# Moving the score maxima and auxiliary rows, and laying out q and k by halves of the head

### What is the reference?

```python
qkv = x @ w_qkv + b_qkv
qkv = qkv.reshape(B, S, H, 3 * hd).transpose(0, 2, 1, 3)
q, k, v = jnp.split(qkv, 3, axis=-1)
...
q = q * cos + rotate_half(q) * sin      # rotate_half: [-upper half, lower half] of a head
k = k * cos + rotate_half(k) * sin
logits = jnp.einsum('bhqd,bhkd->bhqk', q, k) / math.sqrt(hd)
...
score = jax.nn.softmax(jnp.where(causal, logits, ...), axis=-1)
attn = jnp.einsum('bhqk,bhkd->bhqd', score, v)
...
x = _layernorm(x + attn @ w_o + b_o)
x = _layernorm(x + experts(x, token_ids, ctx))
x = _layernorm(x + shared(x) + moe(x))
```

### What does the change do?

The diff does five things. It moves the maxima to one in each of units 1 to 12. It moves the negated maxima's transposes (auxiliary rows) behind the loop over the units, with the value projection's second half behind them in most steps, and moves the products with the values of tile 2 into unit 13. It lays out q and k of a group as the lower halves of its four heads, then the upper halves, in weights, bias, tables and stacking transfers. It writes the swapped halves by two further evictions of ScalarE from PSUM, in place of VectorE's shuffle. And it moves the work on x, the output projection, the residual and the LayerNorm's moments to other units.

```diff
-        A_STEPS = "qkv" + "xxxx" + "qkv" + "qkv" + "qkv" + "oooo"
+        A_STEPS = "qkv" + "xxxx" + "qkv" + "qkv" + "qk" + "oooo" + "v"
...
-        PROJECT_UNIT = {0: (0, 0), 1: (0, 1), 2: (1, 0), 3: (1, 1), 5: (2, 0), 7: (2, 1)}
-        MAX_UNIT = (4, 4, 5, 5, 6, 6, 7, 7, 8, 9, 10, 11)
-        FILL_UNIT = 10
-        SWAP = list(range(HD // 2, HD)) + list(range(HD // 2))
+        Q_AND_K = {0: (0, 0), 1: (0, 1), 2: (1, 0), 3: (1, 1)}
+        PROJECT_UNIT = {0: Q_AND_K | {11: (2, 0), J: (2, 1)}, 1: Q_AND_K | {6: (2, 0), 8: (2, 1)},
+                        2: Q_AND_K | {11: (2, 0), J: (2, 1)}, 3: Q_AND_K | {11: (2, 0), J: (2, 1)},
+                        4: Q_AND_K | {13: (2, 0), J: (2, 1)}}
+        MAX_UNIT = (1, 2, 3, 4, 5, 6, 7, 8, 9, 10, 11, 12)
+        X_UNIT = {9: 0, 11: 1, 13: 2, 14: 3}
+        OUT_UNIT = {5: 0, 7: 1, 9: 2, 11: 3}
...
-                src, q, k = rope[h * HD:(h + 1) * HD, s % 2], qstack[s % 2], kstack[s % 2]
-                for dst, r, c, part in ((k, 0, 1, 1), (q, 0, 0, 1), (k, 1, 1, 0), (q, 1, 0, 1), (k, 2, 1, 1), (q, 2, 0, 0)):
-                    sp.dma_start(dst[r * HD:(r + 1) * HD, h, :].bitcast(F32), src[:, c, part, :]).then_inc(stacked[s % 2][h], 16)
+                both = qkstack[s % 2]
+                for half in range(2):
+                    at = (half * GH + h) * HH
+                    src = rope[at:at + HH, s % 2].rearrange("p c a s -> p (c a) s")
+                    for r, parts in enumerate((slice(1, 4, 2), slice(1, 3), slice(0, 4, 3))):
+                        to = r * HD + half * HH
+                        sp.dma_start(both[to:to + HH, :, h, :].bitcast(F32), src[:, parts, :]).then_inc(stacked[s % 2][h], 16)
...
-                for u in range(J):
-                    if more >= 2 and u in PROJECT_UNIT:
-                        c, half = PROJECT_UNIT[u]
+                for u in range(J + 1):
+                    if u == J and more >= 1:
+                        aux_transposes(s + 1, g + 1)
+                    if more >= 2 and u in PROJECT_UNIT[g]:
+                        c, half = PROJECT_UNIT[g][u]
...
-                    if u in (5, 9):
+                    if g == 1 and more >= G and u in X_UNIT:
+                        x_transposes(b + 1, X_UNIT[u], (b, at_x(X_UNIT[u])))
+                    if g == G and u in OUT_UNIT:
+                        out_project(b, OUT_UNIT[u])
+                    if u in (5, 9, 13):
                         weighted(s, g, (u - 5) // 4)
-                if more >= 1:
-                    aux_transposes(s + 1, g + 1)
-                weighted(s, g, 2)
                 weighted(s, g, 3)
...
                 act.wait_ge(a_done, nA_of(use) + 1)
-                act.activation(rope[:, g % 2, c, 0, :], bankA_of(use)[:], ACT.Identity, bias=bqkv[:, g % G, c:c + 1]).then_inc(a_copied, 1)
+                act.activation(rope[:, g % 2, c, 0, :], bankA_of(use)[:], ACT.Identity, bias=bqkv[:, g % G, c:c + 1])
+                lower, upper = slice(0, P // 2), slice(P // 2, P)
+                act.activation(rope[lower, g % 2, c, 1, :], bankA_of(use)[upper, :], ACT.Identity, bias=bqkv[upper, g % G, c:c + 1])
+                act.activation(rope[upper, g % 2, c, 1, :], bankA_of(use)[lower, :], ACT.Identity, bias=bqkv[lower, g % G, c:c + 1]).then_inc(a_copied, 1)
...
                         if u in (2, 4):
-                            projected(g + 2, u // 2 - 1, step_qkv(b, g, u // 2 - 1))
-                        if u == 6:
-                            stack_hi(s + 2, g, 0)
-                        if u == 8:
+                            projected(g + 2, u // 4, step_qkv(b, g, u // 4))
+                        if u in (7, 11):
+                            stack_hi(s + 2, g, u // 11)
+                        if g == 1 and u == 9:
                             projected_v(g + 2, step_qkv(b, g, 2))
-                        if u == 9:
-                            stack_hi(s + 2, g, 1)
...
                 if more >= 1:
                     aux_rows(s + 1, g + 1)
+                if more >= 2 and g != 1:
+                    projected_v(g + 2, step_qkv(b, g, 2))
...
-            def swapped(n_act, g, c):
-
-                hold(dve, dve_passed, a_copied, n_act + 1)
-                dve.stream_shuffle(rope[:, g % 2, c, 1, :], rope[:, g % 2, c, 0, :], SWAP).then_inc(rope_swap, 1)
-
...
-                        if u in (5, 8):
-                            rotated(s + 2, g, u // 8)
-                        if u in (7, 10):
-                            rotated_lo(s + 2, g, u // 10)
+                        if u in (5, 9):
+                            rotated(s + 2, g, u // 9)
+                        if u in (8, 12):
+                            rotated_lo(s + 2, g, u // 12)
```

More of the change, by code:

```diff
@@ L37 @@
 GH = P // HD
+HH = HD // 2
 G = H // GH
@@ L82, in constants @@
     cos = np.concatenate([-np.cos(angle), np.cos(angle)], 1)
-    c[:, C_SIN:C_SIN + S] = np.tile(sin.T, (GH, 1))
-    c[:, C_COS:C_COS + S] = np.tile(cos.T, (GH, 1))
+    for half in range(2):
+        at = slice(half * P // 2, (half + 1) * P // 2)
+        c[at, C_SIN:C_SIN + S] = np.tile(sin.T[half * HH:(half + 1) * HH], (GH, 1))
+        c[at, C_COS:C_COS + S] = np.tile(cos.T[half * HH:(half + 1) * HH], (GH, 1))
     c[:, C_TILE:C_TILE + SLOTS] = np.arange(SLOTS)
@@ L132, in decoder_layer @@
         phase3_stacks = place[0]
-        qstack, kstack = zip(*[(carve(GH, S), carve(GH, S)) for _ in range(2)])
+        qkstack = [carve(2, GH, S) for _ in range(2)]
+        qstack, kstack = [[a[:, c] for a in qkstack] for c in range(2)]
         place[0] = 0
@@ L207, in decoder_layer, with w_halves, raw_halves @@
         raw_we = probsA[:]
+        def w_halves(w, g, c):
+            a = w[:, :, c, g * P:(g + 1) * P]
+            if c == 2:
+                return [a.rearrange("p k (h d) -> p k h d", h=GH)]
+            a = a.rearrange("p k (o h d) -> p k o h d", o=2, h=GH)
+            return [a[:, :, half] for half in range(2)]
+        def raw_halves(g, c):
+            a = raw_qkv[g].rearrange("p k (h c d) -> p k h c d", h=GH, c=3)[:, :, :, c, :]
+            return [a] if c == 2 else [a[:, :, :, half * HH:(half + 1) * HH] for half in range(2)]
         raw_slot = [x_in[:], raw_even, x_in[:], raw_even, raw_odd, x_in[:]]
@@ L220, in decoder_layer @@
         a_done, a_read, a_copied, xT_hi_ready = sem("a_done"), sem("a_read"), sem("a_copied"), sem("xT_hi_ready")
-        rope_swap, rope_mul, rope_sum = sem("rope_swap"), sem("rope_mul"), sem("rope_sum")
+        rope_mul, rope_sum = sem("rope_mul"), sem("rope_sum")
         rope_hi, rope_lo = sem("rope_hi"), sem("rope_lo")
@@ L257, in decoder_layer @@
         JM = GH * len(MAX_PARTS)
+        STACKED = 6 * 16
         def step(b, g):
@@ L275, in at_qkv @@
         def at_qkv(g, c):
-            return A_AT[g] + c
+            return A_BATCH - 1 if g == G and c == 2 else A_AT[g] + c
         def at_x(tt):
@@ L281, in at_out @@
         def at_out(b, tt):
-            return (3 + (E + 1) * KT if isinstance(b, int) and b == NB - 1 else A_BATCH - TT) + tt
+            return (3 + (E + 1) * KT if isinstance(b, int) and b == NB - 1 else A_BATCH - 1 - TT) + tt
         def at_prep(n):
@@ L360, in _ @@
             sp.dma_start(cst[:, C_SIN:NCONST], const[:, C_SIN:NCONST]).then_inc(tables_loaded, 16)
+            b_v = b_qkv.rearrange("(g h c o d) -> h c o d g", g=G, h=GH, c=3, o=2)
+            for h in range(GH):
+                for c in range(3):
+                    for half in range(2):
+                        at = (h * 2 + half if c == 2 else half * GH + h) * HH
+                        sp.dma_start(bqkv[at:at + HH, :, c], b_v[h, c, half], allow_slow_non_contiguous=True).then_inc(bias_loaded, 16)
             sp.dma_start(tid[:], itok.rearrange("b (t p) -> p (b t)", p=P), allow_slow_non_contiguous=True).then_inc(ids_loaded, 16)
@@ L415, in _ @@
                         for h in range(GH):
-                            sp.wait_ge(stacked[0][h], 96 * STEPS // 2)
+                            sp.wait_ge(stacked[0][h], STACKED * STEPS // 2)
                         sp.dma_start(raw_slot[1], raw[1]).then_inc(raw_loaded[1], 16)
             for h in range(GH):
-                sp.wait_ge(stacked[1][h], 96 * STEPS // 2)
+                sp.wait_ge(stacked[1][h], STACKED * STEPS // 2)
             sp.dma_start(raw_slot[4], raw[4]).then_inc(raw_loaded[4], 16)
@@ L456, in bank_free @@
                 elif i < 2:
-                    acts, dves = ACT_LOOP + ACT_BATCH * b - 1 + i, DVE_LOOP + DVE_BATCH * b - 1 + i
+                    acts, dves = ACT_LOOP + ACT_BATCH * b - 1 + i, DVE_LOOP + DVE_BATCH * b
                     both = True
@@ L508, in score_max @@
                 if m % len(MAX_PARTS) == 0:
-                    pe.wait_ge(stacked[g % 2][h], 96 * stacked_before(b, g) + 96)
+                    pe.wait_ge(stacked[g % 2][h], STACKED * (stacked_before(b, g) + 1))
                 for i, qt in enumerate(part):
@@ L589, in run_step @@
```

(77 more changed lines are left out.)

### What did one profiled run look like?

One profiled execution on the slowest core, in us unless ns is written; L12 is line 12 of the kernel. 1 busy time (PEld: TensorE's weight loads), 2 busy tenths in 40 slices (PEclk: granted clock), 3 DMA queues, 4 the chain that ended last, 5 costly groups with the idle time before them and its releaser, 6 DMA issues.

```text
span 843.8 us, 14605 instructions
## 1 busy us (share of the span) xinstructions
PE 730.4 (87%) x4404; PEld 562.5 (67%) x4405; DVE 524.3 (62%) x1349; ACT 306.5 (36%) x599; POOL 223.5 (26%) x280
## 2 busy tenths in 40 slices
PE   4768989898888997988997783799999999999994
PEld 3635666566655675666664462588888888888884
DVE  3767855676766657566777553366666666666663
ACT  3324445433544425445246622122222222222221
POOL 0503223334153323352151313011111111121111
PEclk9959999999999999899999996799999999999998
DMA  8349633214142331532144512001001011011010
GB/s 246 102 103 267 165 83 95 58 41 127 47 153 51 74 89 50 162 75 66 37 149 107 218 51 75 12 24 32 29 25 37 25 37 37 25 37 37 25 38 3
DMA packets 44408, 65.73 MB, mean 78 GB/s; under 512 B 14280, under 2 KB 16328, under 8 KB 44369
## 3 DMA queue, kind: packets, MB, share of 16 engines
q1 hardware_dynamic: 39840, 56.87, 24.2%
q0 software_dynamic: 2800, 8.43, 2.7%
q10 hardware_dynamic: 1728, 0.01, 0.1%
HBM read 26.43 MB, written 14.46 MB: 48 GB/s over the span
## 4 chain that ended last, share of the span: by engine, by line
PE 74%; DVE 12%; issue 5%; ACT 4%; DMA 3%; SPq 1%; POOL 1%; DVEq 0%; POOLq 0%; ACTq 0%
PE A L443 11%; PE A L444 10%; PE A L445 10%; PE B L512 6%; PE num L547 5%; PE B L661 4%; PE den L547 4%; PE C L534 3%; DVE B L1051 3%; PE num L443 2%; PE num L445 2%; PE num L444 2%; PE C L445 2%; PE C L443 2%; PE C L444 2%
## 5 line engine op out<-in xcount | busy, mean ns | idle before, releaser
L443 PE MATMUL A<-arena 128*128 128x512 f32 (+2 forms) x472 | 178.9, 379 | 7.2 <-DVE arena L1277 2.9
L444 PE MATMUL A<-arena 128*128 128x512 f32 (+2 forms) x472 | 174.7, 370 | 0.0
L445 PE MATMUL A<-arena 128*128 128x512 f32 (+2 forms) x472 | 173.9, 368 | 0.0
L1051 DVE CUSTOM_DVE_ANT_0 B<-B,cst 128x128 f32<-128x128 f32 (+3 forms) x256 | 120.7, 511 | 20.5 <-PE B L512 20.1
L443 PEld LDWEIGHTS A<-arena 128*128 128x128 f32 x472 | 91.7, 194 | 24.8 <-issue 5.0
L512 PE MATMUL B<-arena 96*128 96x256 f32 (+2 forms) x256 | 76.7, 371 | 33.4 <-DVE mx L1051 32.6
L1277 DVE TENSOR_TENSOR arena<-B,arena 128x512 fp32r<-128x512 f32 x77 | 53.0, 688 | 80.0 <-ACT arena L865 80.0
L445 PEld LDWEIGHTS A<-arena 128*128 128x128 f32 x472 | 91.5, 194 | 15.1
L444 PEld LDWEIGHTS A<-arena 128*128 128x128 f32 x472 | 91.8, 195 | 13.5
L534 PE MATMUL C<-arena 128*128 128x256 f32 (+2 forms) x256 | 88.2, 363 | 5.0 <-ACT probsA L779 3.9
L916 POOL TENSOR_TENSOR rope<-rope,cst 128x512 f32<-128x512 f32 x64 | 81.8, 1307 | 26.2 <-DVE rope L1030 26.2
(11 more groups left out here) (153 smaller groups left out, 1310.8 us busy)
## 6 DMA issues: line engine op xcount, KB each, us to landing
arena<-rope SPq DMA_DIRECT2D x384, 64.0 KB, 2.0
probsB<-sorted_rows SPq DMA_DIRECT2D x20, 256.5 KB, 2.7
sorted_rows<-ybuf SPq DMA_DIRECT2D x20, 256.0 KB, 4.2
x_in<-in_x_dram SPq DMA_DIRECT2D x4, 1024.0 KB, 6.7
rows<-in_x_dram SPq DMA_DIRECT2D x4, 1024.0 KB, 7.1
x_in<-in_ctx_dram SPq DMA_DIRECT2D x2, 1024.0 KB, 7.8
rope<-in_ctx_dram SPq DMA_DIRECT2D x2, 1024.0 KB, 8.8
probsA<-in_L_attn_w_qkv_dram SPq DMA_DIRECT2D x2, 768.0 KB, 8.0
```

What stands on the lines that cost most here:

```text
L443: pe.matmul(o, l_hi, r_hi, start=first, stop=False)
L444: pe.matmul(o, l_hi, r_lo, start=False, stop=False)
L445: return pe.matmul(o, l_lo, r_hi, start=False, stop=last)
L1051: a = dve.tensor_tensor_reduce(scores, scores, mask[:, S - w:S], 1.0, -3.0e38, ALU.add, ALU.max, mx[:, qt, h:h + 1])
```

### How long did it take before?

| | before |
|---|---|
| time, median of 3 (lowest to highest) | 845.59 us (845.39 to 846.37) |
| profiled execution: time, span | 845.55 us, 843.8 us |
| busy TensorE, VectorE, ScalarE, GpSimd | 730.4, 524.3, 306.5, 223.5 us |
| busy TensorE of 200 to 300 us | 86.30 us |
| busy TensorE of 500 to 843 us | 313.99 us |
| chain that ended last: TensorE, VectorE, issue, ScalarE, DMA | 74%, 12%, 5%, 4%, 3% |

### What did the forecast say?

TensorE was taken to bound the attention steps, with 38.0 us in three waits. A gain of 30 us less some 4 us given back made 26 us from 845.6, so 820 us, with a range of 804 to 840 us.

### What happened to the run time?

The kernel needs nearly the same time, 0.38% more.

The changed kernel takes 848.09 us (median of 10 runs, 846.44 to 850.29) against 845.39 us (843.49 to 846.71) for the kernel before: ratio 1.0038, 95% interval 1.0024 to 1.0052. It is slower by a small but clear amount; the forecast was 820 us. The profiled execution took 846.44 us with a span of 844.7 us.

What follows compares the result with a forecast made beforehand.

Steps and rivals of the forecast that it cites:

- What bounds the kernel, and which waits the new order removes: Attention steps, 100 to 470 us: TensorE bounds; two thirds of waits before maxima and auxiliary rows go, about 22 us.
- The reason given for the auxiliary rows: End of an attention step: their transposes move behind unit 15, with a tile of values projected right after them.
- "30 us" as the gain: Attention steps: about 22 us from the first two waits, 3 us before x's transposes, some 5 us from the clock.
- the 25 us forecast: TensorE's waits: about 22 us before maxima and auxiliary rows, plus 3 us before the transposes of x.
- "About 5 us back from the clock": Behind step-end gaps, granted clock is down to 0.85 and 0.89 against 1.00; some 5 us come back.
- ScalarE gives back about 4 us: Each q or k projection evicted three times at 686 ns: 2.7 us added per step, some 4 us given back.
- "keep their size and number": Stacking transfers, unchanged in size and number, must land three units earlier, which was expected to just hold.
- The strongest way to the other side: Units 2 to 5: evictions delay exponentials, TensorE waits 2.5 us more per step, clock falls, 851 us; chance of slower 0.08.
- the removal of the shuffles as a gain: VectorE, attention steps: loses two shuffles of 740 ns in a step, listed among the changes behind the gain.

### Why was the prediction wrong?

The main cause of the measured 2.7 us loss: the new order of work gains 17 to 18 us by itself, and three other parts of the same change take all of it back. With q and k in the old layout, the shuffles kept and the residual additions at their old place, the new order alone took 827.6 us. Moving the residual additions ahead of a mask brought it to 836.5 us. From there the 16-partition stacking transfers alone cost 4.3 us (840.8 us). And leaving the two added evictions of each projection out of the full change brought it from 848.1 down to 841.0 us, so they cost 7.1 us. 827.6 + 8.9 + 4.3 + 7.1 = 847.9 us, within 0.2 us of the changed kernel's 848.1 us. What the sum leaves out is the rest of the layout (weights, bias and tables by halves, no shuffles): the new order with the 16-partition transfers and the full change without the added evictions, which differ by it, took 840.8 and 841.0 us. How the 13.2 us between 827.6 and 840.8 us divide is less certain, as the 836.5 us in their midst is the median of four executions from 833.2 to 838.3 us.

The forecast was 845.6 less 30, plus 4, so 819.6 us. Of the 28.5 us between that and the measured 848.1 us, about 12 are missing in what the new order gains (17.8 us in place of 30), 8.9 come from the residual additions, 4.3 from the transfers, and 3.1 from the evictions (7.1 us in place of 4).

Step by step:

- **What bounds the kernel, and which waits the new order removes: right.** The forecast was that two thirds of the 32.5 us of waits before maxima and auxiliary rows would go. They fell from 32.5 to 13.0 us from 100 to 470 us, which is 60%; the 5.5 us before the transposes of x went entirely. The reason given for the auxiliary rows was wrong: their transposes stood behind unit 15 already, and the products with the values of tile 2 moved ahead of them.
- **"30 us" as the gain: this step failed, and by the most.** The sum took each us of these waits as a us of the kernel and put the waits that come in their place at nothing. With the new order alone, at 827.6 us, the waits before maxima, auxiliary rows and the transposes of x fell by 28.2 us over the attention steps (42.0 to 13.8 us), more than the 25 us forecast. But all of TensorE's waits there fell by only 17.3 us (54.3 to 37.0 us), as 8.1 us before the products with the values for GpSimd's masks, 4.6 us for the stacking transfers and 2.4 us more for the context matrix came up. The attention steps became 16.2 us shorter. In the full change the waits there did not fall at all (54.3 and 54.1 us).
- **"About 5 us back from the clock": wrong in sign.** With new gaps in other units the mean granted clock fell from 0.953 to 0.942, and TensorE's busy time for the same 4404 matmuls rose by 3.4 us (730.4 to 733.8 us); in the attention steps it rose by 4.3 us. The new order alone got nothing back in them either (371.0 to 370.9 us); the 2.5 us less that it was busy in the whole kernel (727.9 us) lie ahead of and behind them.
- **ScalarE gives back about 4 us: mechanism right, size off.** An eviction of 64 partitions does take the 0.69 us of the full tile (684 and 681 ns), and the exponentials behind it free the score bank late (0.85 us before a score product in unit 5 of most steps). Without the two added evictions the kernel took 7.1 us less. This alone would have moved 820 us only to 823 us. In the prologue, where they were expected to lie on the path, nothing was lost: the first exponential started at 59.9 us in place of 62.5 us.
- **The stacking transfers "keep their size and number" and land in time: this step failed.** Size and number stayed at 64 KB and 24 a step, but they did not land in time. Already in their old form, with the maxima three units earlier, TensorE waits 5.1 us for them in the new order, against none from 60 to 470 us in the kernel before. The new form adds to it. Of 60 to 470 us they and the queue's other transfers held the 16 transfer engines 44.9% against 34.9%, and each landed in 2.4 us in place of 2.0 us in the kernel that had nothing else of the new layout, where TensorE's waits for them grew to 9.6 us and the time by 4.3 us. The Trainium skill, "SBUF — State Buffer", section "Door 1: The DMA port swizzle", says that a transfer's rate goes with the SBUF ports its partitions reach, four ports for partitions 0 to 15 against eight for 0 to 31. By that rule 16-partition transfers are the slower form; the runs agree in direction, at 46.5% against 36.0% for the same 40.3 MB.
- **GpSimd was left out of the sum: this step failed.** No term of the forecast looked at what the masks wait for once a product with the values stands in unit 13 and a residual addition stands ahead of the mask. The addition waited 6.1 us for the residual rows' transfer and TensorE stood 2.66, 3.33 and 3.32 us. Putting the addition back gave 6.4 us in the full change and 8.9 us in the new order alone. In the full change part of the gain went into one new 5.0 us wait for the context matrix, but a wait of 4.4 us for it stood in the other kernel too. What differs is the wait for the stacking transfers, which rose from 7.2 to 9.2 us in the full change and fell from 5.1 to 4.6 us in the other. The difference of 2.5 us between the two gains is no larger than the spread behind the 836.5 us, and no run isolates it.
- **The strongest way to the other side** was named as the evictions' delay in units 2 to 5, at 851 us. The delay is there, but at 7.1 us it made a third of the 20.3 us that were taken back, not all of it.

The forecast also counted the removal of the shuffles as a gain beside the new order, though both take away the same wait. In the old order of work it is a gain: with the new layout and evictions but the old order the kernel took 839.7 us, 5.3 us under the kernel before: the two shuffles had stood ahead of the crowded maxima (waits for maxima 26.3 to 8.3 us), and in its profiled execution 2.7 us were gained ahead of the first exponential. The new order takes away the same waits by spreading the maxima. After that the shuffles cost TensorE nothing that shows (waits for maxima 13.5 us with them, 13.0 us with neither shuffles nor added evictions), and the new layout only costs: 836.5 us without it, 848.1 us with it.

### What carries over to other kernels?

A wait that is removed is not yet time gained: ask at which wait the engine stops next, and put a price on it. Two changes that remove the same wait do not add; measure each alone before counting both, and keep the one with the fewer side costs. When work moves earlier on the engine that bounds the kernel, list for each engine that feeds it what stands ahead of that piece in its own in-order list, above all a wait for a transfer. A transfer of the same size and count isn't the same transfer when it spans half the partitions.

### What did the runs show of the hardware?

- ScalarE's eviction of 64x512 elements takes as long as that of 128x512: 684 and 681 ns against 686 ns, also when source and destination lie in opposite halves of the partitions.
- With its 64 KB transfers inside SBUF as 16 partitions by two rows, a queue kept the 16 transfer engines for 46.5% of 60 to 470 us, against 36.0% with 32 partitions by one row, its other transfers included (40.3 MB in all). The 64 KB transfers landed in 2.4 us in place of 2.0 us (medians).
- VectorE's sum of 128x512 elements took 1.75 us while GpSimd's products ran, and 0.68 us without them, in the changed kernel; in the kernel before it took 1.8 and 0.68 us. The Trainium skill, "SBUF — State Buffer", section "SBUF: two separate sides", says that a VectorE operation with two SBUF inputs and a GpSimd operation that reads SBUF lock each other out for the whole instruction; this trace agrees: the sum at 232.83 us ends 0.55 us behind the product that was running when it started, and the next product takes 1.72 us in place of 1.27 us.
